# First layer of a two-layer transformer kernel: the next tile's queries and keys are projected as 64x64 quadrants after the first spreading

## The chip, the cores and the metric

The kernel runs on one core of one Trainium2 chip. The metric is the device time of one execution in microseconds, the median of several; lower is better.

## The reference

Two layers over x of 32x64x512. The change acts in the first attention only:

```python
x = x + tanh(g_xattn[0]) * L0_xattn(_layernorm(x), ctx)   # the change is here
x = x + tanh(g_ffn[0])   * L0_ffn(_layernorm(x))          # 16 experts, top 2, and a shared one
x = x + tanh(g_xattn[1]) * L1_xattn(_layernorm(x), ctx, ctx)
x = x + tanh(g_ffn[1])   * L1_ffn(_layernorm(x))

# L0_xattn: 8 heads of 8 channels, 64 channels, window of 16 positions
q = Wq @ x + bq;  k = Wk @ cond + bk;  v = Wv @ cond + bv
k_win, v_win = k[:, :, idx], v[:, :, idx]                 # idx = t + 0..15, padded
attn = softmax(einsum('bhdt,bhdtw->bhtw', q, k_win) * hd ** -0.5)
out = Wo @ einsum('bhtw,bhdtw->bhdt', attn, v_win) + bo
```

All data are float32.

## The kernel before

The first layer goes over 16 tiles of 128 rows, each two batch entries of 64 channels by 512 positions, one turn for each tile, in which the shared expert of the tile before is computed as well. VectorE forms the products of queries and shifted keys (`qk`), TensorE sums them by head (`scores`), VectorE and ScalarE take the softmax. Then TensorE spreads the weights of four window positions at a time over the channels (`spread_round`, four rounds), VectorE multiplies each spreading with shifted values (`av`, two to a round), GpSimd adds halves of six of the eight products, and TensorE applies the output weights and adds up over the window (`out_step`, eight of them) in PSUM banks 6 and 7. The queries and keys of the next tile use the same two banks: they are projected before the first spreading, and must be copied out before the first output step. The weights of the attention lie in `w_att` as two equal 64x64 blocks on the diagonal of a 128x128 matrix. The output steps leave the odd window positions in bank 7 with the halves of the partitions swapped, which ScalarE swaps back as it copies.

Of the kernel before, what the change touches and what calls it, by code (L numbers as in the profile page):

```python
# [17 lines left out]
P = 128  # L18
B, C, T = 32, 64, 512
# [5 lines left out]
LEFT = WINDOW // 2  # L25
# [17 lines left out]
ACT = mybir.ActivationFunctionType  # L43
# [10 lines left out]
SBANK, RBANK, PB_BANKS = 4, 6, 6  # L54
# [9 lines left out]
def later(i, first=1):  # L64

    return not (isinstance(i, int) and i < first)
# [7 lines left out]
def build(nc, a):  # L74
    ctx = ExitStack()
    with ctx:
        def sb(name, shape, dt=F32):
            return ctx.enter_context(nc.sbuf_tensor(name, shape, dt))

        def sem(name):  # L80
            return ctx.enter_context(nc.semaphore(name))
# [3 lines left out]
        w_att = sb("w_att", [P, 8, P])  # L85
        bias_att = sb("bias_att", [P, 8])
# [9 lines left out]
        ctx_t = sb("ctx_t", [P, T])  # L96
        xn = sb("xn", [P, T])
# [10 lines left out]
        ps = ctx.enter_context(nc.psum_tensor("ps", [P, 8, 512], F32))  # L108
# [18 lines left out]
        k_pad = w1(PADDED + 1)  # L127
# [97 lines left out]
        for name in """zeroed small_loaded layer1_loaded shared_loaded iota_done ident_done gates_done gbias_done x_loaded ctx_loaded  # L225
                experts_loaded stats_ready veps_ready rstd_ready a_normed b_normed normed
                late_loaded
                heads_done heads_turned spread_ready q_projected k_projected v_projected q_copied k_copied v_copied
                qk_done d_done diff_read exp_done p_ready bc_done av_read pairs_added w_done r_read xo2_ready x1_done
                x1_ready a_link x2_stored x2_turned x2T_ready logits_done logits_read r_link routed gated g_done u_done  # L230
                tanh_done act_ready act_turned actT_ready down_done xffn_ready ffn_added
                c_link tri_ready counted ranked slots_ready e1_done to_row_ready d_to_tile_ready p_to_tile_ready
                ids_summed ids_ready tables_loaded
                experts_known picked_ready added
                y_col wl_turned wlT_ready const3_loaded gated_bias bias_added q3_done k3_done xn_ready
                qk3_ready v_done v3_copied prT_ready halves_ready half_mixed top_ready s3_done d_link d3_ready e3_done p3_ready pT_done av_done
                xh_ready wo3_done xo3_ready xo3_added xf_turned xfT_ready y3_done out_ready out_stored""".split():
            S[name] = sem(name)
# [8 lines left out]
        s = type("Sems", (), S)  # L247
# [7 lines left out]
        def windows(t, start, n, step, width):  # L255

            return bass.AP(t.tensor, t.offset + start, [list(t.ap[0]), [step, n], [1, width]])
# [286 lines left out]
        def _(act_e):  # L544
            sc = act_e
# [10 lines left out]
            def copy_q(i):  # L556
                sc.wait_ge(s.q_projected, i + 1)
                sc.activation(q, ps[:, RBANK, :], ACT.Identity, bias=bias_att[:, 0:1]).then_inc(s.q_copied, 1)  # L558

            def copy_k(i):  # L560
                sc.wait_ge(s.k_projected, i + 1)
                if later(i):
                    sc.wait_ge(s.d_done, 4 * i)
                sc.activation(k_pad[:, LEFT:LEFT + T], ps[:, RBANK + 1, :], ACT.Identity, bias=bias_att[:, 1:2]).then_inc(s.k_copied, 1)

            def copy_v(i):
                sc.wait_ge(s.v_projected, i + 1)
# [4 lines left out]
            def gate_swapped(i):  # L572

                sc.wait_ge(s.w_done, STEPS * (i + 1))
                if later(i):
                    sc.wait_ge(s.x1_done, i)
                for h in range(2):
                    rows, other = slice(h * C, (h + 1) * C), slice((1 - h) * C, (2 - h) * C)
                    sc.activation(xo2[other], ps[rows, RBANK + 1, :], ACT.Identity, bias=gbias[rows, 0:1],  # L579
                                  scale=gates[rows, 0:1]).then_inc(s.xo2_ready, 1)  # L580
# [18 lines left out]
            def turn(i, before2=True, before=True, after=True):  # L599
                if before:  # L600
                    gate_swapped(i - 1)
                copy_v(i)
                if before2:
                    gate_ffn(i - 2)
                if before:
                    turned(i - 1)
                exps(i)
                if before:
                    gate(i - 1)
                if after:  # L610
                    copy_k(i + 1)
                    copy_q(i + 1)

            sc.wait_ge(s.iota_done, 4)
            copy_k(0)
# [107 lines left out]
        def _(dve):  # L723
# [30 lines left out]
            def qk(i, n):  # L754
                slot, at, nw, w = QK_STEPS[n]
                if n == 0:
                    dve.wait_ge(s.q_copied, i + 1)
                    dve.wait_ge(s.k_copied, i + 1)
                if n == 0 and later(i):
                    dve.wait_ge(s.w_done, STEPS * i - 2)  # L760
                if n == 2 and later(i):
                    dve.wait_ge(s.w_done, STEPS * i)
                if n == 5:
                    dve.wait_ge(s.d_done, 4 * i + 1)
                dve.tensor_tensor(zr[slot][:, at * T:(at + nw) * T].rearrange("p (w t) -> p w t", w=nw),  # L765
                                  q.unsqueeze(1).broadcast_to([P, nw, T]), windows(k_pad, w, nw, 1, T),
                                  ALU.mult).then_inc(s.qk_done, 1)
# [215 lines left out]
            for at in range(0, SLOT_TILES, 32):  # L983
                n = min(32, SLOT_TILES - at)
# [172 lines left out]
        def _(pe):  # L1157
            def mm(out, lhsT, rhs, start=True, stop=True, **kw):
                return pe.matmul(out, lhsT, rhs, start=start, stop=stop, **kw)  # L1159
# [3 lines left out]
                    ins = pe.transpose(out[:, j * P:(j + 1) * P], src[:, j * P:(j + 1) * P], ident[:, :])  # L1163
                ins.then_inc(done, 1)

            def project_q(i):
                pe.wait_ge(s.a_normed, i + 1)
                if later(i, 2):
                    pe.wait_ge(s.r_read, i - 1)
                mm(ps[:, RBANK, :], w_att[:, 0, :], xn[:, :]).then_inc(s.q_projected, 1)  # L1170

            def project_k(i):
                pe.wait_ge(s.ctx_loaded, 16 * (i + 1))
                if later(i, 2):
                    pe.wait_ge(s.xo2_ready, 2 * (i - 1))
                mm(ps[:, RBANK + 1, :], w_att[:, 1, :], ctx_t[:, :]).then_inc(s.k_projected, 1)

            def project_v(i):
                mm(ps[:, 3, :], w_att[:, 2, :], ctx_t[:, :]).then_inc(s.v_projected, 1)
# [44 lines left out]
            def outputs(i, after):  # L1224

                pe.wait_ge(s.p_ready, 1)
                pe.sem_clear(s.p_ready)
                spread_round(0)
                if after:
                    pe.wait_ge(s.q_copied, i + 2)  # L1230
                    pe.wait_ge(s.k_copied, i + 2)
                for m in range(1, ROUNDS):
                    pe.wait_ge(s.av_read, 2 * m - 1)
                    spread_round(m)
                    for n in ((0,), (1, 2), (3, 4, 5, 6, 7))[m - 1]:
                        out_step(n)

            def turn_x2(i):
# [9 lines left out]
            def gate_up(i, half, f):  # L1248
                if f == 0 and half == 0 and later(i):
                    pe.wait_ge(s.xffn_ready, i)  # L1250
                for k in range(TC):
                    at = half * SI + f * P
                    ins = mm(ps[:, half, f * P:(f + 1) * P], w_sgu[:, k, at:at + P], x2T[:, k * P:(k + 1) * P],
                             k == 0, k == TC - 1)
                if f == 3:
                    ins.then_inc(s.u_done if half else s.g_done, 1)
# [10 lines left out]
            def turn(i, before2=True, before=True, after=True):  # L1267
                project_v(i)
                scores(i, 0)
                if before2:  # L1270
                    for f in range(4):
                        down(i - 2, f)
                scores(i, 1)
                if before:
                    turn_x2(i - 1)
                if after:
                    project_k(i + 1)
                if before:
                    pe.wait_ge(s.v_copied, i + 1)
                    route(i - 1)  # L1280
                scores(i, 2)
                if before:
                    gate_up(i - 1, 0, 0)
                scores(i, 3)
                if before:
                    for f in range(1, 4):
                        gate_up(i - 1, 0, f)
                    for f in range(4):
                        gate_up(i - 1, 1, f)
                if after:  # L1290
                    project_q(i + 1)
                outputs(i, after)

            project_q(0)
            project_k(0)
            pe.wait_ge(s.heads_done, 7)
            for f in range(2):
                pe.transpose(ps[:, 0, f * P:(f + 1) * P], heads[:, f, :, :].rearrange("p g j -> p (g j)"),
# [239 lines left out]
```

## Time and profile before

| | before |
|---|---|
| time, median of 3 (lowest, highest) | 939.24 us (936.9, 941.38) |
| the profiled execution: its time, its span | 934.92 us, 933.1 us |
| granted TensorE clock, mean | 0.965 |
| PE busy | 807.6 us (87%) |
| DVE busy | 757.6 us (81%) |
| ACT busy | 258.5 us (28%) |
| POOL busy | 380.2 us (41%) |
| chain that ended last | PE 44%, DVE 29%, POOL 12%, issue 8%, ACT 5% |

PE is TensorE's matmuls, PEld its weight loads, DVE VectorE, ACT ScalarE, POOL GpSimd. The first layer takes about the first 540 us of the span, some 31.5 us to a turn. All matmuls are recorded at one line, that of the helper `mm` (L1159): a float32 matmul is two instructions (one spreading or two output steps are 16, both projections together would be 4). In the timeline a row is a run of like instructions: its start, its duration, and in brackets the idle time of its engine before it with what ended it. The granted clock is a share of 2.4 GHz.

### The profile page before, as it was taken

How to read it: one execution, taken by the hardware profiler on the slowest of the kernel's cores; microseconds unless marked ns; L12 is line 12 of the kernel's file. 1: busy time of each engine (PE TensorE's matmuls, PEld its weight loads, DVE VectorE, ACT ScalarE, POOL GpSimd, SP SyncE). 2: the span in 40 equal slices, each digit the busy share in tenths (PEclk: the TensorE clock that was granted, in tenths of full speed). 3: DMA queues.
4: the chain of work that ended last, by engine and by line, in shares of the span. 5: the costliest groups of instructions: out<-in, count | busy, mean ns of one | idle time of the engine just before them, and what ended most of it. 6: DMA issues, size and time to landing. Idle time of an engine off the chain costs nothing.

```text
span 933.1 us, 19115 instructions
## 1 busy us (share of the span) xinstructions
PE 807.6 (87%) x7137; PEld 516.2 (55%) x7137; DVE 757.6 (81%) x1078; ACT 258.5 (28%) x469; POOL 380.2 (41%) x394
## 2 busy tenths in 40 slices
PE   5679889889899988988998886999999469999986
PEld 1355565466455556646545563777777345555553
DVE  5789988999988999989999865588884277888883
ACT  1111212112112121211212111444444234544452
POOL 2323522542541553354154244366652244444421
PEclk9799999999989999999999997999999779999999
DMA  7012102101102110100000043555454332333310
GB/s 238 3 67 69 50 19 67 56 11 67 67 0 67 67 41 26 67 31 2 34 22 0 13 149 96 158 161 166 158 162 139 118 104 80 103 90 100 92 45 34
DMA packets 32077, 71.01 MB, mean 76 GB/s; under 512 B 6128, under 2 KB 6256, under 8 KB 31792
## 3 DMA queue, kind: packets, MB, share of 16 engines
q1 hardware_dynamic: 25424, 49.88, 15.3%
q0 software_dynamic: 6320, 20.71, 8.0%
q8 instruction: 20, 0.33, 0.1%
q14 instruction: 9, 0.07, 0.0%
q10 hardware_dynamic: 304, 0.01, 0.0%
HBM read 49.88 MB, written 20.71 MB: 76 GB/s over the span
## 4 chain that ended last, share of the span: by engine, by line
PE 44%; DVE 29%; POOL 12%; issue 8%; ACT 5%; DVEq 1%; DMA 1%; POOLq 0%; another core or an unknown queue 0%; ACTq 0%
PE ps L1159 38%; POOL w_exp L421 7%; PE ps L1163 5%; DVE w_exp L795 4%; DVE stats L726 3%; POOL rstd L414 2%; DVE X L1063 2%; DVE ps L773 2%; DVE work L771 2%; ACT ps L591 2%; POOL veps L411 2%; DVE w_exp L765 2%; DVE X L805 1%; ACT work L579 1%; DVE work L865 1%
## 5 line engine op out<-in xcount | busy, mean ns | idle before, releaser
L1159 PE MATMUL ps<-w_exp,work 128*32 128x256 f32 (+1 forms) x1494 | 202.9, 403 | 8.5 <-DVE w_exp L765 8.0
L421 POOL TENSOR_TENSOR w_exp<-w_exp 128x512 f32<-128x512 f32 x96 | 119.8, 1271 | 156.2 <-DVE w_exp L795 155.1
L795 DVE TENSOR_TENSOR w_exp<-ps,work 128x1024 f32<-128x1024 f32 x128 | 150.6, 1218 | 17.0 <-PE ps L1159 13.4
L765 DVE TENSOR_TENSOR w_exp<-work 128x1024 f32<-128x1024 f32 (+1 forms) x96 | 148.2, 1586 | 5.2 <-ACT work L558 5.2
L1159 PEld LDWEIGHTS ps<-w_exp,work 128*32 128x32 f32 (+1 forms) x1494 | 112.6, 135 | 59.5 <-DVE w_exp L765 33.8
L1159 PE MATMUL ps<-work 32*128 32x256 f32 (+1 forms) x1152 | 96.4, 410 | 40.9 <-DVE w_exp L795 36.4
L411 POOL TENSOR_SCALAR veps<-mv 128x1 f32<-128x1 f32 x64 | 26.0, 407 | 242.0 <-DVE mv L731 241.9
L1159 PE MATMUL ps<-w_exp,w_att 64*64 64x256 f32 (+1 forms) x1312 | 106.1, 404 | 20.7 <-ACT w_exp L698 11.5
L1159 PEld LDWEIGHTS ps<-work,w_shared 128*128 128x128 f32 x1024 | 116.7, 192 | 12.4 <-issue 12.4
L1159 PE MATMUL ps<-work,w_shared 128*128 128x128 f32 x1024 | 122.8, 278 | 0.0
L1159 PEld LDWEIGHTS ps<-work 32*128 32x128 f32 (+1 forms) x1152 | 66.3, 198 | 88.8 <-issue 55.7
L492 POOL DMA_INDIRECT work<-x_rows,work x47 | 78.9, 1679 | 65.4 <-PE ps L1163 58.9
L1159 PE MATMUL ps<-w_exp 64*64 64x64 f32 (+1 forms) x1152 | 82.9, 273 | 6.4 <-ACT w_exp L688 2.6
L1159 PEld LDWEIGHTS ps<-w_exp,w_att 64*64 64x64 f32 (+1 forms) x1312 | 48.8, 137 | 61.5 <-issue 25.6
L579 ACT ACTIVATE work<-ps,gbias,gates 64x512 f32<-64x512 f32 x32 | 24.8, 774 | 207.2 <-PE ps L1159 206.8
L1159 PEld LDWEIGHTS ps<-w_exp 64*64 64x64 f32 (+1 forms) x1152 | 42.1, 147 | 53.2 <-issue 49.9
L1159 PE MATMUL ps<-w_shared,work 128*128 128x512 f32 x128 | 60.9, 619 | 0.8 <-DVE work L865 0.8
L1159 PE MATMUL ps<-ctx_t,w_att 128*128 128x512 f32 x96 | 53.1, 635 | 1.9 <-ACT work L619 1.3
L414 POOL TENSOR_TENSOR rstd<-veps,consts 128x1 f32<-128x1 f32 x64 | 47.9, 748 | 12.9 <-POOL veps L411 12.9
L997 DVE SCALAR_TENSOR_TENSOR work<-work,ps 128x128 f32<-128x128 f32 x47 | 13.6, 289 | 46.6 <-ACT work L664 46.6
L1163 PEld LDWEIGHTS ps<-ident,work 128*128 128x128 f32 x252 | 30.4, 143 | 37.8 <-issue 25.3
L726 DVE BATCH_NORM_STATS2 stats<-X 128x6 f32 (+1 forms) x64 | 44.3, 692 | 7.3 <-DVE X L1098 2.9
(148 smaller groups left out, 1032.0 us busy)
## 6 DMA issues: line engine op xcount, KB each, us to landing
y_slots<-work SPq DMA_DIRECT2D x47, 256.0 KB, 2.4
ctx_t<-in_ctx SPq DMA_DIRECT2D x32, 256.0 KB, 2.6
w_exp<-in_w_gu SPq DMA_DIRECT2D x16, 512.0 KB, 3.7
X<-in_x SPq DMA_DIRECT2D x16, 256.0 KB, 4.0
w_exp<-in_w_dn SPq DMA_DIRECT2D x16, 256.0 KB, 4.3
x_rows<-work SPq DMA_DIRECT2D x16, 256.0 KB, 2.0
out<-w_exp SPq DMA_DIRECT2D x16, 256.0 KB, 2.0
w_shared<-in_w_sgu SPq DMA_DIRECT2D x1, 2048.0 KB, 9.4
```

The costliest lines, as they stand in the source:

```text
L411: pool.tensor_scalar(veps[:, :], mv[:, 1:2], EPS, None, ALU.add).then_inc(s.veps_ready, 1)
L414: pool.tensor_tensor(rstd[:, :], veps[:, :], consts[:, 0:1], ALU.pow).then_inc(s.rstd_ready, 1)
L421: pool.tensor_tensor(z[:, 0:SLOT // 4], z[:, 0:SLOT // 4], z[:, SLOT // 4:SLOT // 2], ALU.add).then_inc(s.pairs_added, 1)
L492: pool.indirect_dma_start(out=xg[u], out_offset=None, in_=x2_rows, in_offset=bass.IndirectOffsetOnAxis(ap=ids[:, t:t + 1], axis=0)).then_i ...
L579: sc.activation(xo2[other], ps[rows, RBANK + 1, :], ACT.Identity, bias=gbias[rows, 0:1], scale=gates[rows, 0:1]).then_inc(s.xo2_ready, 1)
L591: sc.activation(ps[:, SBANK:SBANK + 2, :], ps[:, SBANK:SBANK + 2, :], ACT.Exp, scale=HD ** -0.5).then_inc(s.exp_done, 1)
L726: dve.bn_stats(stats[:, :], src).then_inc(s.halves_ready, 1)
L765: dve.tensor_tensor(zr[slot][:, at * T:(at + nw) * T].rearrange("p (w t) -> p w t", w=nw), q.unsqueeze(1).broadcast_to([P, nw, T]), window ...
L771: dve.tensor_reduce(smax, sv.rearrange("p w t -> p t w"), AX.X, ALU.max).then_inc(s.a_link, 1)
L795: dve.tensor_tensor(half_slot(n).rearrange("p (w c t) -> p c w t", w=GW, c=4), ps[:, bank:bank + 2, :].rearrange("p b (h w t) -> p (b h) w ...
L1159: return pe.matmul(out, lhsT, rhs, start=start, stop=stop, **kw)
L1163: ins = pe.transpose(out[:, j * P:(j + 1) * P], src[:, j * P:(j + 1) * P], ident[:, :])
```

## The change

The queries and keys of the next tile are projected by one function, `project_qk`, with four matmuls of 64x64 weights, one to each quadrant of TensorE's array, in place of two matmuls of 128x128 whose weights are half zeros. The keys come out with the halves of the partitions swapped, so ScalarE copies them in two pieces of 64 partitions. The projection moves from two places (keys after `turn_x2`, queries after the last `gate_up`) to behind the first spreading. The first output step moves from behind the second spreading to behind the third, with the second and third step; before it TensorE waits for the copies (`r_free`). ScalarE copies queries before keys. The waits that guard banks 6 and 7, `xn` and `ctx_t` now stand ahead of the last `gate_up`.

```diff
--- before.py
+++ after.py
@@ -561,7 +561,10 @@
                 sc.wait_ge(s.k_projected, i + 1)
                 if later(i):
                     sc.wait_ge(s.d_done, 4 * i)
-                sc.activation(k_pad[:, LEFT:LEFT + T], ps[:, RBANK + 1, :], ACT.Identity, bias=bias_att[:, 1:2]).then_inc(s.k_copied, 1)
+                for h in range(2):
+                    rows, other = slice(h * C, (h + 1) * C), slice((1 - h) * C, (2 - h) * C)
+                    sc.activation(k_pad[other, LEFT:LEFT + T], ps[rows, RBANK + 1, :], ACT.Identity,
+                                  bias=bias_att[rows, 1:2]).then_inc(s.k_copied, 1)
 
             def copy_v(i):
                 sc.wait_ge(s.v_projected, i + 1)
@@ -608,8 +611,11 @@
                 if before:
                     gate(i - 1)
                 if after:
+                    copy_q(i + 1)
                     copy_k(i + 1)
-                    copy_q(i + 1)
+                    sc.wait_ge(s.q_copied, i + 2)
+                    sc.wait_ge(s.k_copied, 2 * (i + 2))
+                    sc.sem_inc(s.r_free, 1)
 
             sc.wait_ge(s.iota_done, 4)
             copy_k(0)
@@ -755,7 +761,7 @@
                 slot, at, nw, w = QK_STEPS[n]
                 if n == 0:
                     dve.wait_ge(s.q_copied, i + 1)
-                    dve.wait_ge(s.k_copied, i + 1)
+                    dve.wait_ge(s.k_copied, 2 * (i + 1))
                 if n == 0 and later(i):
                     dve.wait_ge(s.w_done, STEPS * i - 2)
                 if n == 2 and later(i):
@@ -1163,17 +1169,21 @@
                     ins = pe.transpose(out[:, j * P:(j + 1) * P], src[:, j * P:(j + 1) * P], ident[:, :])
                 ins.then_inc(done, 1)
 
-            def project_q(i):
+            def qk_may_start(i):
+
                 pe.wait_ge(s.a_normed, i + 1)
+                pe.wait_ge(s.ctx_loaded, 16 * (i + 1))
                 if later(i, 2):
                     pe.wait_ge(s.r_read, i - 1)
-                mm(ps[:, RBANK, :], w_att[:, 0, :], xn[:, :]).then_inc(s.q_projected, 1)
-
-            def project_k(i):
-                pe.wait_ge(s.ctx_loaded, 16 * (i + 1))
-                if later(i, 2):
                     pe.wait_ge(s.xo2_ready, 2 * (i - 1))
-                mm(ps[:, RBANK + 1, :], w_att[:, 1, :], ctx_t[:, :]).then_inc(s.k_projected, 1)
+
+            def project_qk(i):
+
+                lo, hi = slice(0, C), slice(C, P)
+                mm(ps[lo, RBANK, :], w_att[lo, 0, lo], xn[lo, :])
+                mm(ps[hi, RBANK + 1, :], w_att[lo, 1, lo], ctx_t[lo, :])
+                mm(ps[hi, RBANK, :], w_att[hi, 0, hi], xn[hi, :]).then_inc(s.q_projected, 1)
+                mm(ps[lo, RBANK + 1, :], w_att[hi, 1, hi], ctx_t[hi, :]).then_inc(s.k_projected, 1)
 
             def project_v(i):
                 mm(ps[:, 3, :], w_att[:, 2, :], ctx_t[:, :]).then_inc(s.v_projected, 1)
@@ -1227,12 +1237,14 @@
                 pe.sem_clear(s.p_ready)
                 spread_round(0)
                 if after:
-                    pe.wait_ge(s.q_copied, i + 2)
-                    pe.wait_ge(s.k_copied, i + 2)
+                    project_qk(i + 1)
                 for m in range(1, ROUNDS):
                     pe.wait_ge(s.av_read, 2 * m - 1)
                     spread_round(m)
-                    for n in ((0,), (1, 2), (3, 4, 5, 6, 7))[m - 1]:
+                    for n in ((), (0, 1, 2), (3, 4, 5, 6, 7))[m - 1]:
+                        if n == 0 and after:
+                            pe.wait_ge(s.r_free, 1)
+                            pe.sem_clear(s.r_free)
                         out_step(n)
 
             def turn_x2(i):
@@ -1273,8 +1285,6 @@
                 scores(i, 1)
                 if before:
                     turn_x2(i - 1)
-                if after:
-                    project_k(i + 1)
                 if before:
                     pe.wait_ge(s.v_copied, i + 1)
                     route(i - 1)
@@ -1285,14 +1295,16 @@
                 if before:
                     for f in range(1, 4):
                         gate_up(i - 1, 0, f)
-                    for f in range(4):
+                    for f in range(3):
                         gate_up(i - 1, 1, f)
                 if after:
-                    project_q(i + 1)
+                    qk_may_start(i + 1)
+                if before:
+                    gate_up(i - 1, 1, 3)
                 outputs(i, after)
 
-            project_q(0)
-            project_k(0)
+            qk_may_start(0)
+            project_qk(0)
             pe.wait_ge(s.heads_done, 7)
             for f in range(2):
                 pe.transpose(ps[:, 0, f * P:(f + 1) * P], heads[:, f, :, :].rearrange("p g j -> p (g j)"),
```

## Rows read from the trace of the kernel before

**Rows 1.** Timeline of one turn at the full clock, from its scores on
```profile
291.99 1.23 DVE L771 TENSOR_REDUCE work<-ps 128x64 f32<-128x1024 f32 x1 [0.30 <-PE ps L1159]
...
301.91 1.15 PE L1159 MATMUL ps<-work 32*128 32x256 f32 x16 [1.51 <-DVE w_exp L795]
...
303.11 7.34 DVE L795 TENSOR_TENSOR w_exp<-ps,work 128x1024 f32<-128x1024 f32 x6 [0.22 <-PE ps L1159]
...
305.46 1.09 PE L1159 MATMUL ps<-w_exp,w_att 64*64 64x256 f32 x16
...
306.88 1.15 PE L1159 MATMUL ps<-work 32*128 32x256 f32 x16 [0.32 <-DVE w_exp L795]
```

**Rows 2.** Timeline of the turn before it, its third and fourth spreadings' products
```profile
271.58 2.35 DVE L795 TENSOR_TENSOR w_exp<-ps,work 128x1024 f32<-128x1024 f32 x2 [1.08 <-PE ps L1159]
...
275.51 2.35 DVE L795 TENSOR_TENSOR w_exp<-ps,work 128x1024 f32<-128x1024 f32 x2 [1.58 <-PE ps L1159]
```

**Rows 3.** Stretch of 4 us: length, busy PE PEld DVE ACT POOL, clock, DMA, GB/s
```profile
268.00:272.00 4.00, 3.54 (x36) 1.80 (x36) 2.77 (x3) 0.00 (x0) 3.87 (x4) 0.56 0.00 0
```

More of the change, by code:

```diff
@@ L227, in build @@
                 late_loaded
-                heads_done heads_turned spread_ready q_projected k_projected v_projected q_copied k_copied v_copied
+                heads_done heads_turned spread_ready q_projected k_projected v_projected r_free q_copied k_copied v_copied
                 qk_done d_done diff_read exp_done p_ready bc_done av_read pairs_added w_done r_read xo2_ready x1_done
```

## The prediction

> In the first layer VectorE sets the pace: its products with the spread weights follow one another from 303.11 us without a pause, each pair waiting for a spreading on TensorE that ends just in time [rows 1]. The two projections (about 1.0 us of TensorE each) are off that path today. The change packs both into one group of 64x64 quadrants and puts it into the 1.51 us in which TensorE idles before the second spreading [rows 1]; eight quadrant passes should take about 1.1 us, as sixteen of half the length take 1.09 us in the output steps [rows 1], so the second spreading is not late. The copies on ScalarE, now three, end before 304 us, well ahead of the first output step.
>
> At the full clock two small terms remain. Without the keys' projection the last scores come about 0.1 us earlier, out of the 0.30 us that VectorE waits for them [rows 1]: 16 turns, -1.6 us. But the first output step now stands with two others between the third and fourth spreading: 0.55 us more from 305.46 us moves the fourth from 306.88 to about 307.1 us, and the seventh product has no slack [rows 1]: +0.2 us a turn, +3.2 us. Together +1.6 us.
>
> The larger term is the clock. In about three of the sixteen turns it falls to half (0.56) in this very stretch, just after the idle piece [rows 3], and VectorE waits 1.08 and 1.58 us for spreadings [rows 2], some 7 us in all. With the gap filled TensorE is busier there, so I expect about half of these falls to go: -3.5 us. A fall that stays costs about 1 us more, since three output steps then run at half clock ahead of the fourth spreading. Sum: about -1 us, 938 us.
>
> The strongest way to the other side: the idle time now left between the second and third spreading, and TensorE's lower total work, make the clock fall as often or oftener; with the late fourth spreading that gives about 944 us.
>
> I predict 938 us, range 931 to 944.5; faster by over 0.5% 0.27, within 0.5% 0.48, slower 0.25.

## The result and the profile after

The changed kernel is slower.

| | before | after |
|---|---|---|
| time, median | 940.31 us (4 runs, 936.9 to 942.07) | 951.44 us (4 runs, 949.31 to 952.2) |
| ratio to before | | 1.0128, 95% interval 1.0099 to 1.0158 |
| the profiled execution: its time, its span | 934.92 us, 933.1 us | 951.37 us, 949.6 us |
| granted TensorE clock, mean | 0.965 | 0.946 |

The page of the changed kernel, busy time by engine and share of the span, and the chain that ended last:

```profile
PE 811.4 (85%) x7201; PEld 519.9 (55%) x7201; DVE 756.2 (80%) x1078; ACT 271.0 (29%) x485; POOL 366.0 (39%) x394
...
PE 44%; DVE 31%; issue 8%; POOL 8%; ACT 5%; DMA 1%; DVEq 1%; another core or an unknown queue 0%; POOLq 0%; ACTq 0%
```

Nearly the same work is done in a longer span: PE is busy 811.4 us (807.6 before), DVE 756.2 us (757.6 before). What has grown is the time between their instructions, and what has fallen is the clock.

The turns show where. Each row is a stretch of the changed kernel from one turn's maximum of the scores to the next one's; the columns are those of [rows 3] (length, busy time of PE, PEld, DVE, ACT, POOL, clock, DMA share, GB/s):

```profile
124.04:156.73 32.69, 28.40 (x303) 18.03 (x304) 30.05 (x39) 7.08 (x10) 13.94 (x14) 1.00 0.15 48
156.73:190.99 34.26, 29.97 (x303) 18.95 (x304) 30.07 (x40) 7.08 (x10) 14.63 (x15) 0.95 0.14 46
190.99:225.15 34.16, 30.21 (x303) 18.53 (x304) 29.93 (x40) 7.08 (x10) 11.54 (x12) 0.95 0.13 46
225.15:259.31 34.16, 30.22 (x303) 18.53 (x304) 29.94 (x40) 7.08 (x10) 12.21 (x14) 0.95 0.13 46
293.48:327.64 34.16, 30.22 (x303) 18.60 (x304) 29.93 (x39) 7.08 (x10) 12.18 (x14) 0.95 0.14 46
464.30:498.46 34.16, 30.22 (x303) 18.66 (x304) 29.94 (x39) 7.08 (x10) 12.20 (x14) 0.95 0.05 15
```

A turn at the full clock takes 32.69 us. From 156.73 us on, each turn has a mean clock of 0.95 and takes 34.16 to 34.26 us (the last 34.03), eleven turns in a row. (The first of these falls begins at 186.75 us, in the scores' matmuls behind the place where the keys' projection had been; the other ten begin within the third spreading.) In the kernel before, turns at the full clock take 32.77 us (not some 31.5 us, as the text ahead of the prediction has it), and only three of the same fourteen have a fall. They are 34.97, 34.97 and 33.72 us long; a turn of each kind, read from the trace of before:

```profile
257.02:291.99 34.97, 32.43 (x299) 19.41 (x300) 29.94 (x39) 6.30 (x9) 12.21 (x14) 0.90 0.14 45
291.99:324.76 32.77, 29.33 (x299) 18.27 (x300) 30.11 (x39) 6.30 (x9) 13.96 (x14) 1.00 0.13 48
390.29:424.01 33.72, 30.76 (x299) 18.83 (x300) 30.10 (x39) 6.30 (x9) 13.95 (x14) 0.95 0.07 23
```

The kernel before was profiled in one of its faster executions, with a mean clock of 0.965. In the 22 executions of it that were timed beside the experiments the clock was 0.952 to 0.967, in most of them 0.955 to 0.961, so a usual execution has probably more low clock than these three falls.

The timeline of one such turn of the changed kernel, the rows that answer to [rows 1] and [rows 2]:

```profile
293.48 1.23 DVE L777 TENSOR_REDUCE work<-ps 128x64 f32<-128x1024 f32 x1 [0.30 <-PE ps L1165]
...
300.74 1.15 PE L1165 MATMUL ps<-work 32*128 32x256 f32 x16 [0.87 <-DVE work L791]
...
302.95 0.69 ACT L558 ACTIVATE work<-ps,bias_att 128x512 f32<-128x512 f32 x1 [5.44 <-PE ps L1165]
...
303.30 1.15 PE L1165 MATMUL ps<-work 32*128 32x256 f32 x16 [0.40 <-DVE w_exp L801]
...
303.67 1.39 ACT L566 ACTIVATE work<-ps,bias_att 64x512 f32<-64x512 f32 x2
...
305.79 1.73 PE L1165 MATMUL ps<-work 32*128 32x256 f32 x16 [1.35 <-DVE w_exp L801]
...
307.46 2.57 PE L1165 MATMUL ps<-w_exp,w_att 64*64 64x256 f32 x24
307.57 2.35 DVE L801 TENSOR_TENSOR w_exp<-ps,work 128x1024 f32<-128x1024 f32 x2 [0.71 <-PE ps L1165]
...
309.96 1.15 PE L1165 MATMUL ps<-work 32*128 32x256 f32 x16
...
311.17 2.36 DVE L801 TENSOR_TENSOR w_exp<-ps,work 128x1024 f32<-128x1024 f32 x2 [1.25 <-PE ps L1165]
```

TensorE idles 0.40 us ahead of the second spreading (1.51 us before), but 1.35 us ahead of the third, where the first output step no longer stands. The third spreading takes 1.73 us instead of 1.15, the three output steps 2.57 us instead of the 1.52 of a turn at the full clock (below), and VectorE waits 0.71 and 1.25 us for the spreadings: 1.96 us, of which a turn loses 1.46 in the end. The clock in slices of half a microsecond, same columns:

```profile
305.50:306.00 0.50, 0.21 (x4) 0.21 (x8) 0.50 (x2) 0.00 (x0) 0.50 (x2) 1.00 0.00 0
306.00:306.50 0.50, 0.50 (x12) 0.44 (x12) 0.50 (x1) 0.00 (x0) 0.50 (x1) 0.72 0.00 0
306.50:307.00 0.50, 0.50 (x12) 0.30 (x4) 0.37 (x1) 0.00 (x0) 0.50 (x1) 0.50 0.00 0
309.00:309.50 0.50, 0.50 (x11) 0.29 (x8) 0.50 (x1) 0.00 (x0) 0.50 (x1) 0.50 0.00 0
309.50:310.00 0.50, 0.50 (x12) 0.04 (x4) 0.43 (x1) 0.00 (x0) 0.50 (x1) 0.87 0.00 0
```

It falls to half (0.50, 1.2 GHz) some 0.4 us after the third spreading has begun, and is back between 309.5 and 310 us. Such slices give the start of a fall: where the clock is either 1.00 or 0.50, a mean of 0.72 over half a microsecond means 0.28 us at 0.50, so from 306.22 us on.

The same stretch in a turn of the changed kernel at the full clock:

```profile
99.89 7.33 DVE L801 TENSOR_TENSOR w_exp<-ps,work 128x1024 f32<-128x1024 f32 x6
...
101.17 1.15 PE L1165 MATMUL ps<-work 32*128 32x256 f32 x16 [0.40 <-DVE w_exp L801]
...
103.66 1.15 PE L1165 MATMUL ps<-work 32*128 32x256 f32 x16 [1.35 <-DVE w_exp L801]
...
104.73 1.52 PE L1165 MATMUL ps<-w_exp,w_att 64*64 64x256 f32 x24
...
106.19 1.15 PE L1165 MATMUL ps<-work 32*128 32x256 f32 x16
...
107.40 2.36 DVE L801 TENSOR_TENSOR w_exp<-ps,work 128x1024 f32<-128x1024 f32 x2 [0.18 <-PE ps L1165]
```

Here the new order costs nothing: VectorE runs through six products from 99.89 us without the pause of 0.22 us that stood ahead of the third product before [rows 1], and has one of 0.18 us ahead of the seventh instead.

By places: at the last turn's scores the changed kernel's profiled execution is 10.2 us behind (532.49 against 522.26 us), at the first expert tile 13.4 us (592.6 against 579.2), at the first softmax of the second layer 13.7 us (764.9 against 751.2), at the end 16.5 us. The medians differ by less, 11.1 us, since the kernel before was profiled in a fast execution. The turns account for the first 10.2 us: falls cost 16.1 us after and 5.4 us before (2.20, 2.20 and 0.95), the fourteen turns are 0.07 us shorter each (-1.0), and the changed kernel enters the first of them 0.5 us later.

### The profile page after: what moved, and what is told of

The parts are those of the page before. It is cut to its first block, busy times and chain, and to the rows that moved or that the text cites. A ratio compares the mean times of both kernels' runs of the same rounds, so it can differ in the third digit from the quotient of the medians.

```text
span 949.6 us, 19302 instructions
## 1 busy us (share of the span) xinstructions
PE 811.4 (85%) x7201; PEld 519.9 (55%) x7201; DVE 756.2 (80%) x1078; ACT 271.0 (29%) x485; POOL 366.0 (39%) x394
## 4 chain that ended last, share of the span: by engine, by line
PE 44%; DVE 31%; issue 8%; POOL 8%; ACT 5%; DMA 1%; DVEq 1%; another core or an unknown queue 0%; POOLq 0%; ACTq 0%
PE ps L1165 39%; DVE w_exp L801 5%; PE ps L1169 4%; POOL w_exp L421 4%; DVE stats L732 3%; DVE w_exp L771 3%; POOL rstd L414 2%; DVE X L1069 2%; DVE ps L779 2%; DVE work L777 2%; POOL veps L411 2%; ACT ps L594 2%; DVE X L811 1%; DVE work L871 1%; DVE work L783 1%
## 5 line engine op out<-in xcount | busy, mean ns | idle before, releaser
L1165 PE MATMUL ps<-work 32*128 32x256 f32 (+1 forms) x1152 | 98.9, 417 | 61.0 <-DVE w_exp L801 28.5
L1165 PEld LDWEIGHTS ps<-work,w_shared 128*128 128x128 f32 x1024 | 119.6, 196 | 13.1 <-issue 13.1
L1165 PE MATMUL ps<-work,w_shared 128*128 128x128 f32 x1024 | 125.7, 282 | 0.0
L1165 PE MATMUL ps<-w_exp,w_att 64*64 64x256 f32 (+1 forms) x1312 | 112.4, 433 | 15.3 <-ACT w_exp L704 11.5
L1165 PE MATMUL ps<-w_exp 64*64 64x64 f32 (+1 forms) x1152 | 85.0, 277 | 6.4 <-ACT w_exp L694 2.6
L1165 PEld LDWEIGHTS ps<-w_exp,w_att 64*64 64x64 f32 (+1 forms) x1312 | 53.8, 151 | 60.3 <-issue 25.9
L1165 PE MATMUL ps<-ctx_t,w_att 64*64 64x512 f32 (+1 forms) x128 | 54.6, 655 | 2.0 <-ACT work L625 2.0
```

## Experiments

Six kernels were run, four together and then two. For each, the turns with a fall are counted among the fourteen that lie between the scores of the second and the sixteenth turn, in the one execution that was profiled; it need not be the median one, so the counts and the medians agree only roughly. Each ratio is taken against runs of the kernel before on the same chip, whose medians were 939.97 us for the first four and 939.39 us for the last two.

| kernel | time, us | ratio to before (95%) | turns with a fall | turn without, with a fall, us |
|---|---|---|---|---|
| before | 940.31 | | 3 | 32.77; 34.97, 33.72 |
| changed | 951.44 | 1.0128 (1.0099 to 1.0158) | 11 | 32.70; 34.16 |
| order of the steps alone | 957.23 | 1.0181 (1.0155 to 1.0207) | 14 | none; 34.13 |
| changed, first step back | 944.10 | 1.0048 (1.0023 to 1.0073) | 8 | 32.75; 34.31 |
| changed, third gap filled | 949.85 | 1.0109 (1.0083 to 1.0136) | 8 | 32.70; 34.26 |
| changed, front gap filled | 955.17 | 1.0166 (1.0141 to 1.0190) | 10 | 33.06; 34.53 |
| changed, keys' place filled | 949.57 | 1.0112 (1.0080 to 1.0143) | 12 | 32.70; 34.17 |
| changed, third gap and keys' place filled | 936.36 | 0.9968 (0.9954 to 0.9982) | 0 | 32.70; none |

### The order of the output steps alone

```diff
 # in the kernel before
-                    for n in ((0,), (1, 2), (3, 4, 5, 6, 7))[m - 1]:
+                    for n in ((), (0, 1, 2), (3, 4, 5, 6, 7))[m - 1]:
```

> The kernel before, with the order of the output steps alone changed: the first step moves from behind the second spreading to behind the third; both projections stay whole and where they were. Theory G: the gap between the second and third spreading grows from 0.56 to about 1.35 us as in the changed kernel, and the one of 1.51 us ahead of the second is still there, so the clock falls in most turns and the time is 948 to 956 us. Rival F: the falls come with the projections' new form or with the idle time ahead of the first spreading, so this kernel takes 938 to 943 us.

Measured: 957.23 us (956.33 to 958.28), slower than the whole change. Every turn is a slow one; stretches from scores to scores:

```profile
62.99:97.08 34.09, 30.73 (x299) 18.97 (x300) 29.95 (x40) 6.30 (x9) 10.32 (x11) 0.95 0.14 48
267.70:301.83 34.13, 30.73 (x299) 18.95 (x300) 29.97 (x39) 6.30 (x9) 13.22 (x14) 0.95 0.14 46
472.50:506.63 34.13, 30.73 (x299) 18.95 (x300) 29.97 (x39) 6.30 (x9) 13.23 (x14) 0.95 0.05 15
```

Timeline of TensorE in one of them:

```profile
274.96 1.15 PE L1159 MATMUL ps<-work 32*128 32x256 f32 x16
277.62 1.15 PE L1159 MATMUL ps<-work 32*128 32x256 f32 x16 [1.51 <-DVE w_exp L795]
280.10 2.09 PE L1159 MATMUL ps<-work 32*128 32x256 f32 x16 [1.34 <-DVE w_exp L795]
282.12 2.07 PE L1159 MATMUL ps<-w_exp,w_att 64*64 64x256 f32 x24
```

The gap ahead of the third spreading is 1.34 us with that of 1.51 us still in front of the second, and the third spreading runs at half clock (2.09 us). One line, with no projection touched, makes more than the whole loss; the time is even 1.2 us above theory G's range (948 to 956 us). Rival F (938 to 943 us) falls. It isn't a matter of how much TensorE has to do either: this kernel has as many TensorE instructions in a turn as the kernel before (299), only in another order.

### The third gap filled

```diff
 # in the changed kernel, spreading loop
+                    if m == 2:
+                        pe.wait_ge(s.av_read, 2)
+                        for f in range(2):
+                            for c in range(2):
+                                rows = slice(32 * c, 32 * (c + 1))
+                                mm(ps[:, spread_bank(m, c), f * GW * CT:(f + 1) * GW * CT], spread[rows, f, :],
+                                   diff[rows, m * GW * CT:(m + 1) * GW * CT])
                     pe.wait_ge(s.av_read, 2 * m - 1)
                     spread_round(m)
```

> The changed kernel, with half of the third spreading issued twice: its first two strips go once more (eight instructions, same result) into the 1.35 us in which TensorE idles between the second and the third spreading. Theory G (the gap that the moved output step leaves there lets the granted clock fall in each turn, and those falls are the whole loss): turns of the first layer back from 34.16 to about 32.7 us, no clock of 0.95 in them, time 932 to 938 us. Rival F (the falls come from the 0.87 us of idle time ahead of the first spreading, or from the 64x64 form of the projections, which these instructions do not touch): turns stay at about 34.2 us, time 949 to 953 us.

Measured: 949.85 us (947.95 to 951.09), inside the rival's 949 to 953 us and far above theory G's 932 to 938. But the falls are no longer where they were. The filled stretch of a slow turn runs at the full clock (second spreading and filling together, then the third, 0.23 us apart):

```profile
269.22 2.26 PE L1165 MATMUL ps<-work 32*128 32x256 f32 x24 [0.40 <-DVE w_exp L801]
271.71 1.15 PE L1165 MATMUL ps<-work 32*128 32x256 f32 x16 [0.23 <-DVE w_exp L801]
272.79 1.53 PE L1165 MATMUL ps<-w_exp,w_att 64*64 64x256 f32 x24
```

and the fall comes 17 us later in the same turn, behind the place that the keys' projection has left:

```profile
286.45 0.66 PE L1169 MATMUL ps<-ident,work 128*128 128x128 f32 x4 [0.22 <-DVE work L749]
287.89 1.03 PE L1165 MATMUL ps<-work 128*128 128x16 f32 x8 [0.78 <-ACT work L554]
288.86 1.94 PE L1165 MATMUL ps<-w_exp,work 128*32 128x256 f32 x16
290.72 1.88 PE L1165 MATMUL ps<-work,w_shared 128*128 128x128 f32 x8
```

```profile
288.50:289.00 0.50, 0.50 (x8) 0.47 (x11) 0.50 (x2) 0.00 (x0) 0.00 (x0) 0.85 0.00 0
289.00:289.50 0.50, 0.50 (x8) 0.25 (x9) 0.50 (x1) 0.00 (x0) 0.00 (x0) 0.50 0.00 0
```

All eight falls of this kernel lie there. After the four transposes TensorE waits 0.78 us for ScalarE's copy before the router's logits, where it projected the keys before (1.02 us). The scores' matmuls behind take 1.94 us instead of 1.07. That wait is in the changed kernel too. So the filling removed the first place of falls and laid a second one open; the theory was right on the place and wrong that it was the only one.

### The first output step put back

```diff
 # in the changed kernel
-                    for n in ((), (0, 1, 2), (3, 4, 5, 6, 7))[m - 1]:
+                    for n in ((0,), (1, 2), (3, 4, 5, 6, 7))[m - 1]:
```

> The changed kernel, with the first output step alone put back behind the second spreading. It must wait there for the three copies of queries and keys (they end 1.8 us after the second spreading starts), so it runs right ahead of the third spreading and takes 0.66 us out of the gap of 1.35 us. Theory G: the falls of each turn go, turns of 32.7 to 32.9 us, time 934 to 942 us. Rival F: time 949 to 953 us.

Measured: 944.10 us (10 runs, 941.49 to 949.82), 2 us above what theory G gave, 5 us below its rival. Seven of the 11.1 us come back. The eight falls that the profiled execution (946.04 us) still has are all in the second place; one began at 291.45 us, in this row of scores' matmuls, which takes 1.07 us at the full clock:

```profile
291.26 1.81 PE L1165 MATMUL ps<-w_exp,work 128*32 128x256 f32 x16
```

Why the median lies 5.8 us below that of the third gap filled, with as many falls in the two profiled executions, is not shown; its clock was higher in most of its executions (0.951 to 0.960 against 0.947 to 0.951).

### The gap ahead of the first spreading filled

```diff
 # in the changed kernel
+                    at = SI + 3 * P
+                    for k in range(TC):
+                        mm(ps[:, 1, 3 * P:4 * P], w_sgu[:, k, at:at + P], x2T[:, k * P:(k + 1) * P],
+                           k == 0, k == TC - 1)
                     gate_up(i - 1, 1, 3)
```

> The changed kernel, with the last gate-up product of each turn (eight instructions of 128x128, about 0.93 us) computed twice, which fills the 0.87 us of idle time ahead of the first spreading and leaves the gap ahead of the third alone. Theory G: turns stay at about 34.2 us, time 949 to 953 us. Rival F in its first form (the idle time ahead of the first spreading lets the clock fall): turns of about 32.8 us, time 935 to 941 us.

Measured: 955.17 us (955.06 to 956.5). Ten turns still fall, and the rest have grown to 33.06 us, since the doubled product is too long for the gap. The time is above both ranges, and with turns that have grown it cannot tell the two apart; what rules out this gap as the cause are the ten falls with it filled.

### The keys' place filled, alone and with the third gap

```diff
 # in the changed kernel, where project_k(i + 1) was
+                if after:
+                    pe.wait_ge(s.ctx_loaded, 16 * (i + 2))
+                    if later(i + 1, 2):
+                        pe.wait_ge(s.xo2_ready, 2 * i)
+                    mm(ps[:, RBANK + 1, :], w_att[:, 1, :], ctx_t[:, :])
```

> The changed kernel with the keys' projection alone computed once more in its old place, so that the idle time of 0.78 us ahead of the router's logits is filled and the gap of 1.35 us ahead of the third spreading stays. Theory G2: the falls behind the third spreading stay, from the turn on in which the first one comes, 10 to 14 turns of 34.2 us, 949 to 957 us. If the place of the keys' projection alone starts the row of falls (in the changed kernel the first of the row, at 186.75 us, is there, and only then do they sit behind the third spreading): few falls, 935 to 942 us.

Measured alone: 949.57 us (947.73 to 953.25), in the range of theory G2, twelve slow turns of 34.17 us, from 123.01 us on. So the keys' place doesn't start the row, and that reading (935 to 942 us) falls. The falls all begin within the third spreading (one began at 306.47 us, 12.6 us into its turn).

> The changed kernel with two places of idle time filled: half of the third spreading issued twice ahead of it, and the keys of the next tile projected whole once more where the change took that projection away (ahead of the router's logits; its result is overwritten by the quadrants' later). In the kernel with the first filling alone the clock still fell in eight turns, from 220.58 us on each time where the keys' projection had been. Theory G2 (the falls that the change adds have these two places and no third): no turn of 34 us or at most three of the fifteen, 933 to 941 us, with turns of 32.7 us in between. Rival L (falls are a matter of where the turns stand in time, and filling only moves them to the next weak place, such as the 0.87 us ahead of the first spreading): six or more turns of about 34 us, 945 to 952 us.

Measured with both: 936.36 us (6 runs, 935.03 to 937.02). Stretches from scores to scores:

```profile
59.12:91.85 32.73, 30.29 (x313) 18.97 (x314) 29.94 (x39) 7.09 (x10) 10.32 (x11) 1.00 0.14 49
189.94:222.64 32.70, 30.30 (x313) 18.98 (x314) 30.08 (x39) 7.09 (x10) 13.95 (x14) 1.00 0.15 48
288.04:320.74 32.70, 30.30 (x313) 18.97 (x314) 30.08 (x39) 7.09 (x10) 13.96 (x14) 1.00 0.14 48
451.54:484.24 32.70, 30.30 (x313) 18.98 (x314) 30.08 (x39) 7.09 (x10) 13.95 (x14) 1.00 0.05 16
```

None of the fourteen turns has a fall, and all take 32.7 us, with ten more TensorE instructions in each than the changed kernel has. The gap of 0.88 us ahead of the first spreading is still there. Filling one place gives 1.6 or 1.9 us, neither clear of the noise; filling both gives 15.1, as theory G2 had it (933 to 941 us). Rival L (945 to 952 us) falls.

### How the falls repeat

The starts of the falls, read from the clock in slices of half a microsecond, stand 34.13 us apart in nearly every pair of neighbouring turns with a fall: 272.08, 306.22, 340.35 us in the changed kernel, 245.72, 279.86, 313.99 with the order alone. (Two pairs are some 17.07 us apart, where the place of the fall changes from one turn to the next, as after 186.75 us.) This isn't the length of the turn: with the front gap filled, in turns of 34.53 us, they begin at 343.41, 377.54 and 411.68 us. Where a turn with a fall lasts 34.13 to 34.17 us, the next turn meets the fall at nearly the same point (12.83 us into the second turn of the row in the changed kernel, 12.56 us into its last), and the row went on to the end of the layer (11, 14 and 12 turns). With the third gap filled such a turn lasts 34.26 us; the falls began 29.88, 29.76, 29.64 and 29.45 us into four turns, always earlier, and the row ended after the fourth; a second row was at its fourth turn when the layer ended:

```profile
123.87:156.57 32.70, 29.52 (x311) 18.70 (x312) 30.07 (x40) 7.09 (x10) 13.95 (x14) 1.00 0.13 48
156.57:190.82 34.25, 31.07 (x311) 19.62 (x312) 30.07 (x39) 7.09 (x10) 14.62 (x15) 0.95 0.14 46
259.40:293.67 34.27, 31.09 (x311) 19.59 (x312) 30.07 (x40) 7.09 (x10) 13.94 (x13) 0.95 0.13 46
293.67:326.36 32.69, 29.52 (x311) 18.70 (x312) 30.07 (x40) 7.09 (x10) 13.28 (x12) 1.00 0.13 48
```

With the first step back (34.31 us) a row ended after four turns as well. In the kernel before, a fall makes a turn of 34.97 or 33.72 us, and each was followed by a turn at the full clock. That the difference between the turn's length and 34.13 us decides how long a row lasts fits all of this; no run changed it alone.

## Why the prediction was wrong

**What the kernel's time hangs on.** VectorE's products in the first layer wait for TensorE's spreadings, which end just in time at the full clock. This was right: where the clock halves, the third spreading took 1.73 us instead of 1.15 and VectorE waited 0.71 and 1.25 us.

**The main cause.** The change made the clock fall in eleven of fourteen turns of the first layer instead of three, and a turn with a fall takes 34.16 us instead of 32.70: 11 x 1.46 = 16.1 us against a kernel without any, where the three before cost 5.4 us (counts of one profiled execution each; the medians are 940.31 us before and 951.44 us after). Two new idle pieces of TensorE let it fall: 1.35 us ahead of the third spreading, which the first output step has left, and 0.78 us ahead of the router's logits, which the keys' projection has left. Shown by runs: with that one step moved in the kernel before, and nothing else (not even the amount of TensorE's work), 957.23 us and falls in all fourteen turns; with the step put back in the changed kernel 944.10 us; with one of the two pieces filled by repeated matmuls 949.85 and 949.57 us; with both filled 936.36 us and no turn with a fall, 15.1 us below the changed kernel's 951.44 and 0.9968 of the kernel before.

**The step that failed.** It is the term of the clock: "with the gap filled TensorE is busier there", so half of the falls go (-3.5 us). I took the piece of 1.51 us ahead of the second spreading as the one that lets the clock fall. It was filled, to 0.40 us. But I weighed only the place that got the work and not the three that gave it. From the last product of the shared expert to the third spreading the idle pieces added up to 2.07 us before (1.51 and 0.56) and to 2.62 us after (0.87, 0.40 and 1.35), so TensorE was not busier there. I named the idle time between the second and third spreading only in my sentence on how the kernel could come out slower, and did not look at the keys' old place at all beyond counting a gain from it. The sign of the largest term was wrong: not -3.5 us, but about +11 (16.1 less 5.4).

**The third place.** The piece of 0.87 us ahead of the first spreading, where the queries' projection had been, is new as well. It is not the cause: with it filled, ten turns still fell; with the other two filled and this one open, none did.

**The size of the other side.** My sentence on a slower outcome, that the idle time left ahead of the third spreading and the lower total work make the clock fall as often or oftener, had the right mechanism and gave 944 us, as if about as many falls stayed and each cost 1 us more. The price was not far off. Two of the three falls before lasted 6.83 us and cost 2.20 us each; the third lasted 3.42 us and cost 0.95. The eleven after last 3.41 us and cost 1.46, 0.5 us more than the one before of their length. What was missing was the count. The three falls before, each followed by a turn at the full clock, did not tell me that they would come in rows.

**Slips in the working.** I put the three falls at some 7 us in all; by the lengths of their turns they cost 5.4. My terms (+1.6, -3.5, and 1 us more for each of the 1.5 falls that stay) add up to about -0.4 us, not -1. Neither changes the outcome.

**The small terms.** I counted 0.1 us a turn for scores that come earlier without the keys' projection, and 0.2 us for a fourth spreading that comes later behind three output steps. The 0.1 us did not come: VectorE still waits 0.30 us, because the logits in front wait for ScalarE's copy, not for the projection (they start 1.44 us after the transposes, as before). The 0.2 us was right (0.18 us of waiting), but 0.22 us of waiting at the second spreading went away. Together a turn at the full clock changed by -0.07 us where I had +0.1.

**The quadrants.** The estimate of 1.1 us for both projections in 64x64 quadrants was right: eight instructions lie between 301.81 and 302.90 us, and the second spreading starts when its input is ready. The Trainium skill, "TensorEngine Tiling (Array Packing)", section "64×64 Mode (4 tiles)", lists four tiles in this mode, one for each pairing of an input half with an output half of the partitions; the trace agrees, with four matmuls starting within 0.02 us (301.81 to 301.83).

**What stays open.** The last 6.3 us of the profiled difference lie behind the last turn's scores (2.7 us by the end of the routing, more later). The clock was low longer there too: by slices of half a microsecond at 0.50 for about 34 us before and 48 us after. The kernel with both places filled has about 52 us of it and takes 5.8 us more than the kernel before for this part, which uses up the 5.4 us by which it is ahead at the last turn's scores. Why the clock is low longer there is not shown. What decides in which turn the first fall of a row comes was not tried, nor a turn whose length alone is changed.

## What to carry to other kernels

When work of TensorE is moved into an idle piece, list the pieces that it leaves as carefully as the one that it fills: here moving about 2 us of matmuls off their places, in turns in which TensorE was only some 89% busy, turned three falls of the clock into eleven. A loop in which every turn is slow by the same amount may be a loop that always falls at the same point; read the clock turn by turn before blaming the dependencies. Repeating a harmless matmul in the suspected pieces, first one and then all of them, is a cheap test. One filling alone may show almost nothing in the time, so look where the falls have gone.

## What the runs showed of the hardware

- The clock fell to half behind idle pieces of only 0.78 us (behind the transposes) and 1.35 us (behind the second spreading). The Trainium skill, "TensorE: Matmul & The Clock Gate", section "A second HAM failure mode: psum-queue depth-cycling", tells of a kernel whose clock goes up and down because TensorE idles briefly and often between groups of matmuls; this trace agrees: in the turn from 293.48 us on, in which the clock fell, no idle piece of TensorE is longer than 1.35 us.
- In rows of falls the starts are 34.13 us apart, in turns of 34.13 us as in turns of 34.53 us. Rows were long where the turn with a fall has nearly that length (34.16 us, eleven turns, up to the end of the layer) and shorter where it is a little longer (34.26 us, four turns).
- The same work in another order changed the clock: with one output step moved, and 299 TensorE instructions in a turn as before, falls came in fourteen of fourteen turns instead of three.
- Doing more work made the kernel faster: about 2 us of repeated matmuls in each turn took the time from 951.44 to 936.36 us.
